# Routing stage written out with rows turned where they lie, four x buffers and three queue-row buffers; layer-norm statistics per piece

### What is the reference?

```python
mod = (silu(c) @ wmod).reshape(1, 6, 1, 256)
sa, ca, ga, sb, cb, gb = (mod[:, i] for i in range(6))
ga = (2 * (ga >= 0) - 1) * maximum(abs(ga), 0.25)      # gb alike
h = layernorm(x) * (1 + ca) + sa
x = x + ga * attention(h, Wq, bq, Wk, bk, Wv, bv, Wo, bo)   # ... @ Wo + bo
h = layernorm(x) * (1 + cb) + sb
scores = h @ gate_w + gate_b                           # 4096 x 8
topk_vals, topk_idx = top_k(scores, 2)
x = x + gb * combine(softmax(topk_vals), experts(h))   # relu MLP, 256 -> 1024 -> 256
```

### What was edited?

In `attention_inputs` the statistics are made per piece of x: count, variance, square root and factors of piece 0 come first, so that ACT can normalise chunks 0 and 1 while the other pieces are still counted. PE's first turn waits only for the copied modulation columns and the identity; the wait for gates and prepared weights stands behind it. The pieces 2 and 3 and the gates are worked in between steps of the chunk loop. The count is no hardware loop any more.

In `route` all hardware loops are written out. PE turns `mixed` where it lies (no `m_now`, no copy by SP). The gate is multiplied into Wo once, and the gated bias is cut into three bf16 parts, stacked on 96 rows and added by one small matmul per tile, so DVE's multiplication and POOL's `add_bias` go. x has four buffers, loaded ahead; `xs` has three slots. PE's and ACT's steps are split and put in another order. SP issues x of four chunks, all of W1 and b2 first, then per chunk the store of the sum, the next x and a part of W2.

```diff
+            deviate(0)
             normalise(0)
+            act.wait_ge(mod_ready, 1)
+            nc.scalar.copy(mod_raw[:], ps_turn[:, 0, 0:8]).then_inc(mod_kept, 1)
             normalise(1)
+            act.wait_ge(mod_ready, 2)
+            nc.scalar.copy(gate_raw[:], ps_k[:, 0, :].rearrange("p (a d) -> p a d", a=2)).then_inc(mod_kept, 1)
+            act.wait_ge(act_step, 1)
+            act.wait_ge(cols_ready, 1)
             modulate(0)
+            deviate(1)
             for c in range(NC):
                 keep_one(c, 0, kf, ps_k, 1.0, bk)
                 if c + 1 < NC:
                     modulate(c + 1)
+                if c == 2:
+                    deviate(3)
                 if c + 2 < NC:
                     normalise(c + 2)
+                if c == 0:
+                    deviate(2)
                 keep_one(c, 1, qf, ps_q, HD ** -0.5, bq_scaled)
...
-            pe.wait_ge(act_step, 3)
-            pe.wait_ge(pool_step, 10 + 2 * KD)
-            pe.wait_ge(w_in, 16 * 6)
+            pe.wait_ge(mod_kept, 1)
+            pe.wait_ge(pool_step, 3)
...
             turn(0)
+            pe.wait_ge(mod_kept, 2)
+            pe.wait_ge(pool_step, 10 + 2 * KD)
+            pe.wait_ge(w_in, 16 * 6)
...
+            count_part(0)
+            vary_part(0)
+            norm_part(0)
+            count_part(1)
+            make_cols()
+            vary_part(1)
+            dve.wait_ge(w_in, 16 * 6)
             split_low(0)
+            norm_part(1)
+            make_gates()
+            count_part(2)
+            vary_part(2)
             for c in range(NC):
                 split(c, 0, kf, kparts, k_stored)
                 if c + 1 < NC:
                     split_low(c + 1)
+                if c in (0, 2):
+                    norm_part(2 + c // 2)
+                if c == 1:
+                    count_part(3)
+                    vary_part(3)
                 split(c, 1, qf, qparts, q_stored)
...
+            for c in range(X_SLOTS):
+                load_x(c)
+            for e in range(E):
+                sp.dma_start(keep["w1"][:, e], dram["W1"][e].rearrange("(k p) f -> p k f", p=P)
                              ).then_inc(keep["weights_in"], 16)
             sp.dma_start(keep["b2"][:], ...)
+            for c in range(NC):
+                store_sum(c)
+                if c + X_SLOTS < NC:
+                    load_x(c + X_SLOTS)
+                if c < E - 3:
+                    sp.dma_start(keep["w2"][:, c], ...)
...
-            def add_bias(c, u, it):
-                pool.wait_ge(x_in[u], it * 16 + 16)
-                nc.gpsimd.tensor_tensor(x_now[:, u], x_now[:, u], bo_gated..., ALU.add).then_inc(x_biased, 1)
+            for c in range(NC):
+                u = c % SLOTS
                 pool.wait_ge(rows_placed, c + 1)
                 for j in range(CB):
                     for i in range(2):
                         pool.indirect_dma_start(dram["queue"], ..., xs[:, u, j, :], None).then_inc(scattered[u], 16)
...
+            def project(c):
+                pe.wait_ge(a_kept, c + 1)
+                if c > 0:
+                    pe.wait_ge(sum_ready, c)
                 for j in range(CB):
                     for k in range(KD):
+                        nc.tensor.matmul(ps_o[:, j, :], aT[:, k, j * P:(j + 1) * P], wo[:, k, :],
+                                         start=k == 0, stop=False)
+                    ins = nc.tensor.matmul(ps_o[:, j, :], share_bf[:], bo_stack[:], start=False, stop=True)
                 ins.then_inc(projected, 1)
...
+            turn_mixed(0)
+            pe.wait_ge(wo_gated, 1)
+            project(0)
+            turn_mixed(1)
+            for c in range(NC):
+                if c + 1 < NC:
+                    project(c + 1)
+                if c > 0:
+                    count_chunk(c - 1)
+                turn_rows(c)
+                if c + 2 < NC:
+                    turn_mixed(c + 2)
+                score_chunk(c)
             count_chunk(NC - 1)
...
+            for c in range(NC):
+                normalise(c)
+                modulate(c)
+                if c + 2 < NC:
+                    keep_turned(c + 2)
...
+            for k in range(KD):
+                ins = nc.vector.tensor_tensor(wo[:, k, :], wo[:, k, :], gates[:, 0, :], ALU.mult)
...
+            dve.sem_inc(wo_gated, 1)
...
-                nc.vector.tensor_tensor(gated[:], ps_o[:], gates[:, 0, :]..., ALU.mult).then_inc(o_read, 1)
-                nc.vector.tensor_tensor(chunk, gated[:], x_now[:, u], ALU.add).then_inc(sum_ready, 1)
+                nc.vector.tensor_tensor(mixed[:, c * CB:(c + 1) * CB, :], ps_o[:], x_now[c % X_SLOTS],
+                                        ALU.add).then_inc(sum_ready, 1)
```

More of the change, by code:

```diff
@@ L248, in _, with deviate @@
             nc.scalar.mul(bq_scaled[:], bq[:], HD ** -0.5).then_inc(act_step, 1)
[L249 to L258, removed]
+            def deviate(n):
+                part = slice(n * NT // LOADS, (n + 1) * NT // LOADS)
+                act.wait_ge(var_ready, n + 1)
+                nc.scalar.activation(std[:, part], var[:, part], ACT.Sqrt, bias=eps[:, 0:1]).then_inc(std_ready, 1)
             def normalise(c):
                 u = c % 2
+                act.wait_ge(norm_ready, c * LOADS // NC + 1)
                 if c >= 2:
@@ L383, in _, with count_part @@
                                         ALU.mult).then_inc(rows_ready, 1)
-            for n in range(LOADS):
+            def count_part(n):
                 dve.wait_ge(x_in[n], 16)
[L387 to L390, removed]
@@ L407, in _ @@
[L407 to L416, removed]
@@ L417, in _ @@
[L417 to L422, removed]
+                for t in range(n * NT // LOADS, (n + 1) * NT // LOADS):
+                    nc.vector.bn_stats(stats[:, t, :], x[:, t, :]).then_inc(stats_ready, 1)
@@ new lines, in norm_part, with make_cols @@
+            def norm_part(n):
+                part = slice(n * NT // LOADS, (n + 1) * NT // LOADS)
+                dve.wait_ge(std_ready, n + 1)
+                step.inc(nc.vector.reciprocal(rstd[:, part], std[:, part]))
+                step.wait(dve)
+                nc.vector.scalar_tensor_tensor(out=shift[:, part], in0=mean2[:, part], scalar=-0.5, in1=rstd[:, part],
+                                               op0=ALU.mult, op1=ALU.mult).then_inc(norm_ready, 1)
+            def make_cols():
+                dve.wait_ge(mod_kept, 1)
+                step.inc(nc.vector.tensor_copy(mod_cols[:], mod_raw[:]))
+                step.wait(dve)
+                for n in (2, 6):
+                    ins = nc.vector.tensor_scalar_add(mod_cols[:, n:n + 2], mod_raw[:, n:n + 2], 1.0)
+                ins.then_inc(cols_ready, 1)
@@ new lines, in make_gates @@
+            def make_gates():
+                dve.wait_ge(mod_kept, 2)
+                step.inc(nc.vector.tensor_scalar(gate_sign[:], gate_raw[:], 0.0, 2.0, ALU.is_ge, ALU.mult))
+                step.inc(nc.vector.scalar_tensor_tensor(out=gate_abs[:], in0=gate_raw[:], scalar=-1.0, in1=gate_raw[:],
+                                                        op0=ALU.mult, op1=ALU.max))
+                step.wait(dve)
+                step.inc(nc.vector.tensor_scalar(gate_size[:], gate_abs[:], 0.25, None, ALU.max))
+                step.wait(dve)
+                step.inc(nc.vector.scalar_tensor_tensor(out=gates[:], in0=gate_sign[:], scalar=-1.0, in1=gate_size[:],
+                                                        op0=ALU.add, op1=ALU.mult))
@@ L1312, in _ @@
                 sp.dma_start(dram["queue"][bass.ds(end, P), :], zeros[:]).then_inc(ends_cleared, 16)
-            for u in range(2):
-                sp.wait_ge(sum_ready, NC + u + 1)
-                store_sum(NC - 2 + u)
             sp.wait_ge(ends_cleared, 16 * E)
@@ new lines, in _ @@
+            bo.inc(ins)
+            bo.inc(nc.vector.tensor_tensor(bo_rows[:], bo_rows[:], gates[:, 0, :], ALU.mult))
+            for n in range(2):
+                bo.wait(dve)
+                bo.inc(nc.vector.tensor_copy(bo_parts[:, n], bo_rows[:]))
+                bo.wait(dve)
+                bo.inc(nc.vector.tensor_tensor(bo_rows[:], bo_rows[:], bo_parts[:, n], ALU.subtract))
+            bo.wait(dve)
+            for n in range(2):
+                bo.inc(nc.vector.tensor_copy(bo_stack[n * THIRD:(n + 1) * THIRD], bo_parts[n * THIRD:(n + 1) * THIRD, n]))
```

263 lines of the change are left out of this document (94 added, 169 removed).

### Where does the old version spend its time?

The page is one execution under the profiler, slowest core; times in us unless marked ns, Lnnn a source line. Parts: engine busy times, 40 slices in busy tenths (PEclk is TensorE's granted clock), DMA queues, the critical chain, the costliest instruction groups (busy, mean ns, idle before and its releaser), DMA issues. The chain is left out here.

```text
span 2013.5 us, 46788 instructions
## 1 busy us (share of the span) xinstructions
PE 1776.0 (88%) x18707; PEld 1000.5 (50%) x18707; DVE 612.1 (30%) x1436; ACT 1577.0 (78%) x2074; POOL 290.5 (14%) x333
## 2 busy tenths in 40 slices
PE   4953999999999998999999999676189999999995
PEld 3832333333333333333333333355178888888884
DVE  4964000000000000000000000245366677667662
ACT  2732899998999998999999999322178888888883
POOL 1000100001100011000020000146412222222221
PEclk9975999999999999999999999766599999999997
DMA  4455400004000022000010000565332222222223
GB/s 141 157 150 126 91 10 10 10 10 91 18 10 10 10 49 51 18 10 10 5 31 10 10 2 2 208 231 199 112 91 37 37 37 37 38 38 38 38 38 97
DMA packets 84187, 116.63 MB, mean 58 GB/s; under 512 B 9468, under 2 KB 75964, under 8 KB 83388
## 3 DMA queue, kind: packets, MB, share of 16 engines
q1 hardware_dynamic: 66920, 90.84, 16.1%
q0 software_dynamic: 13296, 17.80, 5.2%
q10 hardware_dynamic: 3760, 5.03, 0.9%
HBM read 72.90 MB, written 40.74 MB: 56 GB/s over the span
## 5 line engine op out<-in xcount | busy, mean ns | idle before, releaser
L1112 ACT ACTIVATE at_probs<-at_scores 128x1536 f32<-128x1536 f32 (+2 forms) x756 | 1022.6, 1435 | 52.7 <-PE at_scores L1013 47.4
L1013 PE MATMUL at_scores<-at_q_rows,kept_k_rows 99*32 99x512 bf16 (+3 forms) x9920 | 616.0, 361 | 32.8 <-ACT at_probs L1112 16.9
L1030 PE MATMUL at_out<-at_probs,kept_v 128*17 128x512 f32 (+3 forms) x4832 | 586.9, 565 | 5.1 <-DVE at_out_T L1125 4.7
L1013 PEld LDWEIGHTS at_scores<-at_q_rows,kept_k_rows 99*32 99x32 bf16 x9920 | 238.0, 96 | 556.5 <-ACT at_probs L1112 344.3
L1125 DVE COPY at_out_T<-at_out 128x512 f32<-128x512 f32 x32 | 22.1, 692 | 967.1 <-PE at_out L1030 967.1
L1790 PE MATMUL ex_ps_y<-kept_w,kept_mixed 128*128 x1136 | 258.8, 381 | 2.9 <-ACT kept_mixed L1851 2.9
L1097 POOL TENSOR_SCALAR_AFFINE_SELECT at_probs<-at_probs 128x512 f32<-128x512 f32 (+2 forms) x156 | 83.4, 543 | 1004.0 <-ACT at_probs L1112 1002.1
L1790 PEld LDWEIGHTS ex_ps_y<-kept_w,kept_mixed 128*128 128x128 f32 x1136 | 211.4, 191 | 29.7 <-issue 3.4
L1851 ACT ACTIVATE kept_mixed<-ex_ps_hT,kept_b 128x128 f32<-128x128 f32 x568 | 154.6, 383 | 78.4 <-PE ex_ps_hT L1782 78.4
L1030 PEld LDWEIGHTS at_out<-at_probs,kept_v 128*17 128x17 f32 x4832 | 127.6, 98 | 130.0 <-DVE at_out_T L1125 20.5
L1876 DVE TENSOR_TENSOR ex_w_low<-kept_w,ex_w_high 128x1024 fp32r<-128x1024 f32 x142 | 167.8, 1222 | 38.9 <-ACT ex_w_high L1824 38.0
(11 more groups left out here) (225 smaller groups left out, 1296.0 us busy)
## 6 DMA issues: line engine op xcount, KB each, us to landing
kept_w<-in_W SPq DMA_DIRECT2D x16, 1024.0 KB, 10.0
kept_mixed<-queue SPq DMA_DIRECT2D x71, 129.5 KB, 2.1
k_parts<-kparts SPq DMA_DIRECT2D x8, 768.0 KB, 3.7
q_parts<-qparts SPq DMA_DIRECT2D x8, 768.0 KB, 3.7
at_q_rows<-q_parts SPq DMA_DIRECT2D x32, 192.0 KB
kept_k_rows<-k_parts SPq DMA_DIRECT2D x4, 1120.0 KB
x_rows<-in_x SPq DMA_DIRECT2D x4, 1024.0 KB, 14.0
kept_k_rows<-k_parts SPq DMA_DIRECT2D x8, 512.0 KB
```

The costliest lines, as they stand in the source:

```text
L1013: ins = nc.tensor.matmul(ps_s[b:b + CT, c % 2, at:at + part], k_rows[:, k + b:k + b + CT], q_rows[:, q:q + part], start=True, stop=True)
L1030: ins = nc.tensor.matmul(ps_o[h * CT:h * CT + HD + 1, first:C], v[:, kb, g * GH + h, :], probs[:, slot, column:column + width], start=i == ...
L1112: nc.scalar.activation(probs[:, c % RING, 0:width], ps_s[:, c % 2, 0:width], ACT.Exp).then_inc(exped, 1)
```

### What were the times without the change?

| | us |
|---|---|
| time before, median of 3 runs (2011.85 to 2013.97) | 2013.33 |
| the profiled execution, its own time | 2015.3 |
| its span, first to last instruction | 2013.5 |
| attention inputs | 130 |
| softmax bounds | 96 |
| attention | 1048 |
| routing | 182 |
| experts | 557 |

### What was predicted before the run?

An idle start plus DVE-bound loop bounds attention inputs, a chain of waits bounds routing. Savings of 7.7 and 44.9 sum to 52.6 us: 2015.3 becomes 1962.7, or 1960.7 from the median, said as 1961; range 1946 to 1984.

### Faster or slower?

New time over old: 0.9704, so faster.

| | before | after |
|---|---|---|
| median time, us | 2012.6 | 1951.7 (1950.9 to 1954.8) |
| the profiled execution, its time and span | 2015.3, 2013.5 | 1954.75, 1951.9 |
| attention inputs end (next stage starts) | 130.1 | 119.8 |
| routing: starts, lasts until the experts' first instruction | 1274.0, 182.4 | 1263.3, 131.7 |

The change makes the kernel faster: after takes 0.9704 of before (95% interval 0.9685 to 0.9724), some 61 us less where 52.6 was forecast. In the two traces 10.3 us come from the attention inputs and 50.7 from routing; every other stage is as long as it was, to within 0.4 us.

What follows compares the result with a forecast made beforehand.

Steps and rivals of the forecast that it cites:

- The first stage: Attention inputs: keys cut 12.5 us earlier, less 4.8 added to DVE's loop, net 7.7 earlier (bounds 5.5 to 9.5).
- The order by hand: Attention inputs, new sequence timed step by step: factors at 19.3, low part starting at 27.2, keys cut at 34.9.
- What DVE does ahead of the cut: Attention inputs: factors of piece 1, gates, count and moments of piece 2, 6.5 us before DVE cuts keys.
- Start of routing: Routing up to its first scatter: small weights in 1.6 us later, at 1281.0; first scatter ready at 1313.7.
- The 7.0: Third projection before routing's first scatter, with bias, in the step from 1304.7 to 1311.7.
- The period: One routing chunk, set by PE's program order: 11.4 us, with half of the projections at the low clock.
- Rows 7: Earlier routing trace: PE 1.96 of 2.00 us busy with scores and a turn, then granted clock fell to 0.51.
- the second rival: Routing: the prediction's clock passage gives this name to closed gaps holding 2.4 GHz throughout; no separate chance under it.
- GpSimd as the bound: Routing: PE stays at the high clock, its 10.1 us equals POOL's 10.1; 1952 us, chance 0.15.
- The low clock throughout: Routing: PE stays at the low clock, period 16.3 us; 1989 us in all, chance 0.12.
- The weights were late: Start of routing: SP's large transfers go first, small loads land 26 us later than taken; 1987 us, chance 0.04.
- The slow scatters: Routing: denser DVE work holds up POOL's scatters, 1.99 us each instead of 0.96; 2020 us, chance 0.07.

Runs made afterwards that it cites:

- The filled kernel: After with five unused identity transposes added on TensorE in each chunk, just before the scores; measured 1947.7 us, ratio 0.9671.

### Why was the prediction right, and where it was not?

**What bounds the kernel.** Right: an idle start and a DVE loop, and a chain of waits, in two independent stages.

**The first stage.** The order by hand held: factors at 19.3 as forecast, the low part 26.67 for 27.2, keys cut at 33.73 for 34.9. The gain was 10.3 us instead of 7.7, because two terms were too large. What DVE does ahead of the cut took 5.9, not 6.5. And the loop grew by 3.4 (33.73 to 116.75, before 47.44 to 127.05), not 4.8: the moments of a piece take 0.75 rather than 1.0 and a set of factors 0.3 rather than 0.5. I had taken these steps to cost the same for a piece as for all of x; for 8 tiles instead of 32 they are shorter (the reciprocal 0.20 for 0.35), and in the loop none of them waits for ACT's square root. That makes 4.1 in all; most of what is left is DVE's idle time in the loop, 2.5 us before and 2.0 after.

**Start of routing.** The step that failed. I took the weights in 1.6 later than before, bound +5; they came 6.5 later in the profiled execution, and 4.4 to 5.1 later in the five other traces with the same loads. So the row that I drew the bound from was good, and the choice inside the bound was not. In the first stage the last small load landed 8.2 us after it was issued; here it was 8.2 too (1266.86 to 1275.09; 6.4 to 7.1 in those five), and 2.9 in before, where it was in at 1279.38:

```profile
1275.97 0.52 ACTq L1453 DMA_DIRECT2D rt_b_rows<-in_b  x1
```

That is 5.3 of the 6.5, and the other 1.2 is ACT, which issued the five loads more slowly. To take only 1.6, because the loads are small, had no row behind it. That the first scatter still came 39.2 after the start (forecast 40.5) is luck, of errors that cancel: the third projection took 4.0 instead of 7.0 and the scores 2.0 instead of 2.8, as PE was at the high clock there, and the first two projections and the last steps took 2 less together. The 7.0 was also a slip: the half-and-half projection of the period is 6.05.

**The period.** 10.44 instead of 11.4, and PE in its program order is the cause as forecast. The projection with bias took 5.67 for my 6.05, so half at the low clock was close. The rest is small change: the count 0.35 for 0.5, the turn 0.91 for 1.07, the scores 1.81 for 1.95, no gaps of 0.3, and 1.70 for 1.55 until the modulated rows are there. For the four bias matmuls, an estimate of 0.4 to 1.2 us a chunk follows: with them a projection took 4.16 at the high clock (1287.77 to 1291.93) against 3.72, and a quarter of one 1.92 at the low clock against 6.50/4. My 1.0 lies inside.

**The clock.** The reasoning was wrong. From a fall during scores and a turn I argued that closing gaps would not hold it. The filled kernel holds it through seven projections with 0.7 us a chunk. The Trainium skill (TensorE: Matmul & The Clock Gate, What's actually happening) says that the throttled state is the default and activity releases it. The granted clock of 0.92 to 1.00 a chunk in place of 0.84 agrees, and I had set above it. Rows 7 show when the clock fell, not why. That half of the projection's time at the low clock came out about right is therefore no proof of the reasoning. (The prediction calls 2.4 GHz throughout the second rival; in its own list it is the first, GpSimd as the bound.)

**The end and the sum.** POOL's last three chunks took 30.1 (1356.32 to 1386.4; forecast 30.3), the tail 8.6; over all kernels here it is 8.3 to 10.9, so nothing is to be read into it. The forecast of 1961 is 9.3 above the 1951.7: 2.6 from the first stage and 5.8 from routing, where the five periods from the first scatter to the sixth took 53.8 instead of 57, the first scatter and the tail came to 1.2 less each, and the last three chunks to 0.2. The rest is the median of before, 0.7 lower than in front of the prediction, and rounding.

**The rivals.** GpSimd as the bound gave 1952, the measured time, though not as described: PE is not at the high clock in after and sets the chunk by 0.33. It came true where PE was relieved. The low clock throughout did not come. The weights were late, but by 6.5 and not by 26. The slow scatters did not come: of 64 the shortest took 955 ns, the longest 1174, with DVE's sum reading PSUM and SBUF beside them. The 1.99 of the earlier trace rows did not return; in before seven scatters behind the first took 1.28 to 1.99.

### What carries over to other kernels?

When loops are written out and loads issued early, hold the large transfers until the small ones that open the stage have landed; here that one wait gave 7.5 us. Count a buffer by the time from its filling to its release against the period. A slot of queue rows is in use for some 29 to 32 us (16.9 until its scatters start, 10.1 of scatters, 1.6 to 5.3 until the last has landed, as read where ACT waited in the kernel with two slots). At a period of 10.4 this wants three slots; two cost 24 us. Four buffers of x, on the other hand, were no faster than two. And in a stage of mixed work, look at the granted clock inside one period before taking a matmul's length as given.

### What was not expected of the hardware?

Five small loads were in 4.6 to 5.3 us after the block's start when alone. They took 9.7 to 11.8 when another engine began at the same moment to issue 9.4 to 10.5 MB, and 9.4 beside 2 MB. Five transposes of 0.7 us together in each 10 us chunk kept TensorE at 2.4 GHz in every projection after the first (granted clock 0.92 to 1.00 by chunk), where it ran at 0.84 in most chunks without them, although it was busy for 9.8 of 10.5 us there.
